# Reordered ranks, transposes, counts and first tile loads in a fused attention and expert kernel

### What does this kernel compute?

```python
# x: (16, 256, 128) f32; 16 heads of 8; 24 experts of width 512, top 2
x = x + attention(layernorm(x))     # low-rank q and kv, rotary parts added, softmax(q k / scale) v, then Wo
def ffn(x):                         # x = layernorm(x)
    scores = xt @ gate_w + gate_b
    topv, topi = jax.lax.top_k(scores, 2)
    gates = softmax(topv)
    for e in range(24):
        h = gelu(xt @ w1[e] + b1[e])
        out = out + cw[:, e:e + 1] * (h @ w2[e] + b2[e])   # cw: the gates of the two chosen experts, else 0
x = x + ffn(layernorm(x))
```

### Which lines change?

On TensorE the ranks of batch b-3 move from head 9, between its scores and the weighing of values, to the end of head 8, and the transposes of batch b-2 (`x2_turned`) from the same place in head 13 to the end of head 12. In SyncE's last step the first two tile loads are issued ahead of `load_weighed` instead of behind it. On VectorE `early_counts` runs at the head of each `h` and over heads 0 to 6 instead of 3 to 7; `late_counts` over tiles 17 to 19 instead of 16 to 19; and `next_rows` of batch 13 goes from before the tile pipeline into its first step.

```diff
--- before.py
+++ after.py
@@ -519,8 +519,8 @@
                 second_weights(slice(4, 6), b * H)
                 second_weights(slice(6, 8), b * H)
                 store_inverse(b - 1)
+                first_tiles()
                 load_weighed(b - 1)
-                first_tiles()
                 for k in range(FIRST_LOADS, AHEAD):
                     load_tile(Tile(0, k, 0))
                 store_weighed(b)
@@ -816,15 +816,6 @@
                     if g == 2 and turns(held, q):
                         turn_max(b, s, q)
 
-                    if h == 9 and held.route:
-                        after_turn(b, 3)
-                        rank(b - 3)
-                    if h == 13 and held.mix:
-                        if held.lead:
-                            after_turn(b + 1, 0)
-                        else:
-                            pe.wait_ge(table_done, 1)
-                        x2_turned(b - 2, s, pa)
                     if h == 1 and held.weigh:
                         for t in range(QT):
                             weigh(b - 1, 1 - s, NQ - 1, t)
@@ -853,12 +844,21 @@
                         if h == 4:
                             after_turn(b, 2)
                             project_out(b - 2, pa)
+                        elif h == 12:
+                            if held.lead:
+                                after_turn(b + 1, 0)
+                            else:
+                                pe.wait_ge(table_done, 1)
+                            x2_turned(b - 2, s, pa)
                         elif h == 14 and not held.lead:
                             gate(b - 2, pa)
                     if held.route:
                         if h == 0:
                             after_turn(b, 1)
                             gate(b - 3, pa)
+                        elif h == 8:
+                            after_turn(b, 3)
+                            rank(b - 3)
                     if not held.prepare and h in (8, 10, 12):
                         wait(pe, vst_done, NB)
                         keep_warm(2 + 3 * (h - 8) // 2, pb)
@@ -1372,23 +1372,26 @@
             def early_counts(h):
 
                 full = rk[(NB - 5) % 2][:, QT, :]
-                if h == 3:
+                if h == 0:
                     dve.wait_ge(rank_done, NB - 3)
                     link(nc.vector.tensor_tensor(count[:, 0, :], full, consts[:, C_BASE:C_BASE + NE], ALU.subtract))
                     link(nc.vector.tensor_copy(counti[:, :], count[:, 0, :]))
-                elif h == 4:
+                elif h == 1:
                     link(nc.vector.tensor_scalar(counti[:, :], counti[:, :], 7, None, ALU.arith_shift_right))
                     link(nc.vector.tensor_copy(count[:, 1, :], counti[:, :]))
-                elif h == 6:
+                elif h == 2:
                     sum_counts(count[:, 1, :])
                     pass_counts(C_PART)
-                elif h == 7:
+                elif h == 3:
                     weigh_counts(count[:, 1, :])
                     sum_places()
+                elif h == 4:
                     expert_place()
                     link(nc.vector.tensor_tensor(place_[:, 3:4], consts[:, C_PART:C_PART + 1], place_[:, 3:4], ALU.subtract))
+                elif h == 5:
                     first_place()
                     row_place()
+                elif h == 6:
                     bound_place()
                     assert links[0] == FIRST_PLAN
                 elif h == 11:
@@ -1433,6 +1436,8 @@
                 held = Held(b)
                 for h in range(H):
                     q, g = divmod(h, NG)
+                    if isinstance(b, int) and b == NB - 1:
+                        early_counts(h)
                     if isinstance(b, int) and b < 4 and h in (2, 5, 8):
                         m = 4 + 3 * b + h // 3
                         stats_x(m * QT, (m + 1) * QT)
@@ -1480,8 +1485,6 @@
                             sum_rows(b - 3)
                         elif h == 13:
                             place(b - 3, 1 - s)
-                    if isinstance(b, int) and b == NB - 1:
-                        early_counts(h)
 
             nc.vector.memset(one16[:, :], 1.0).then_inc(set_v, 1)
             nc.vector.memset(vm[0][:, :, :, :], 0.0).then_inc(set_v, 1)
@@ -1570,23 +1573,22 @@
             def late_counts(n):
 
                 after = rk[s][:, QT, :]
-                if n == 16:
+                if n == 17:
                     link(nc.vector.tensor_tensor(count[:, 0, :], after, consts[:, C_BASE:C_BASE + NE], ALU.subtract))
                     link(nc.vector.tensor_scalar(counti[:, :], count[:, 0, :], float(P - 1), None, ALU.add))
-                elif n == 17:
                     link(nc.vector.tensor_scalar(counti[:, :], counti[:, :], 7, None, ALU.arith_shift_right))
                     link(nc.vector.tensor_copy(count[:, 1, :], counti[:, :]))
                     link(nc.vector.tensor_tensor(left[:, 0, :], count[:, 1, :], taken[:, 0:NE], ALU.subtract))
+                elif n == 18:
                     link(nc.vector.tensor_tensor(left[:, 1, :], count[:, 1, :], taken[:, 1:NE + 1], ALU.subtract))
                     sum_counts(left[:, 0, :])
-                elif n == 18:
                     pass_counts(C_LATE)
                     weigh_counts(left[:, 1, :])
                     sum_places()
+                elif n == 19:
                     expert_place()
                     link(nc.vector.scalar_tensor_tensor(place_[:, 3:4], consts[:, C_LATE:C_LATE + 1], taken[:, 0:1], place_[:, 3:4],
                                                         ALU.add, ALU.subtract))
-                elif n == 19:
                     first_place()
                     row_place()
                     limit_place()
@@ -1602,6 +1604,7 @@
             def finish_attention(n):
 
                 if n == 0:
+                    next_rows(last - 2, s)
                     choose_rows(last - 2, s)
                     sum_rows(last - 2)
                     place(last - 2, s)
@@ -1655,7 +1658,6 @@
                     place(last, s)
                 elif n == 16:
                     limits()
-                    late_counts(n)
                 elif n == 22:
                     nc.vector.tensor_tensor(gtmp[:, 0, :], top_all[:, :, 1], top_all[:, :, 0], ALU.subtract).then_inc(gate_st, 1)
                 else:
@@ -1675,7 +1677,6 @@
             dve.wait_ge(pv_full, NB * H)
             take_tile(Tile(0, 0, 0))
             normalise_out(last - 1)
-            next_rows(last - 2, s)
             tile_pipeline(dve, tile_step)
```

### What did one profiled run look like?

One profiled execution on the slowest core, in us unless ns is written; L12 is line 12 of the kernel. 1 busy time (PEld: TensorE's weight loads), 2 busy tenths in 40 slices (PEclk: granted clock), 3 DMA queues, 4 the chain that ended last, 5 costly groups with the idle time before them and its releaser, 6 DMA issues.

```text
span 550.6 us, 16855 instructions
## 1 busy us (share of the span) xinstructions
PE 515.2 (94%) x4372; PEld 390.8 (71%) x4373; DVE 385.3 (70%) x1181; ACT 338.3 (61%) x877; POOL 338.0 (61%) x616
## 2 busy tenths in 40 slices
PE   8799989999999999999999996999999999999965
PEld 6565555666666666666666664899899999999932
DVE  7697786888888788878887863677555555555426
ACT  2237766777776777777766663565455555555634
POOL 5746645687777778777876443657655545555510
PEclk9899998999999999999999997999999999999997
DMA  7345674565557555655555276322222212221057
GB/s 241 111 146 154 191 209 110 178 193 154 151 148 198 142 176 157 186 156 162 169 175 159 87 231 206 99 60 71 69 76 68 58 52 64 65 62 49 2 187 272
DMA packets 64977, 74.95 MB, mean 136 GB/s; under 512 B 13666, under 2 KB 50283, under 8 KB 64800
## 3 DMA queue, kind: packets, MB, share of 16 engines
q1 hardware_dynamic: 58976, 63.73, 39.8%
q0 software_dynamic: 4864, 8.54, 4.7%
q10 hardware_dynamic: 1088, 2.10, 1.2%
HBM read 50.96 MB, written 24.54 MB: 137 GB/s over the span
## 4 chain that ended last, share of the span: by engine, by line
PE 61%; DMA 12%; DVE 10%; issue 7%; SPq 4%; POOL 1%; ACT 1%; DVEq 1%; ACTq 0%; POOLq 0%
PE s L965 13%; PE s L973 12%; PE s L668 8%; PE pv L706 7%; PE s L694 4%; DVE mx L1195 3%; DMA w<-mrow 3%; PE pb L731 2%; DMA few<-weighed_out 2%; PE pb L732 2%; DMA weighed_out<-weighed_sb 2%; PE pm L694 2%; SPq L461 1%; PE pv L747 1%; PE pb L726 1%
## 5 line engine op out<-in xcount | busy, mean ns | idle before, releaser
L1195 DVE TENSOR_REDUCE mx<-s 128x2 f32<-128x512 f32 x256 | 171.0, 683 | 50.5 <-PE s L668 47.4
L1170 ACT ACTIVATE pr<-s,wts 128x128 f32<-128x128 f32 x352 | 100.7, 369 | 81.6 <-PE s L965 81.5
L1912 POOL DMA_INDIRECT results<-pr,ridx x88 | 94.9, 1078 | 68.3 <-DVE pr L1370 45.8
L1014 ACT ACTIVATE pr<-s 128x512 f32<-128x512 f32 x176 | 102.4, 593 | 44.8 <-PE s L694 42.2
L668 PE MATMUL s<-w 72*128 72x256 bf16 x512 | 99.4, 275 | 3.9 <-DMA w<-parts_out 1.9
L973 PE MATMUL s<-w,pr 128*128 x704 | 93.6, 276 | 1.8 <-ACT pr L1170 1.8
L973 PEld LDWEIGHTS s<-w,pr 128*128 128x128 f32 x704 | 86.1, 193 | 2.4 <-issue 2.4
L1800 POOL DMA_INDIRECT dispatched<-pay,pos x64 | 64.7, 1010 | 33.3 <-DVE pos L1343 23.0
L668 PEld LDWEIGHTS s<-w 72*128 72x128 bf16 x512 | 39.4, 100 | 46.3 <-DVE mx L1195 19.3
L706 PE MATMUL pv<-pr,vm 128*32 128x256 f32 x1024 | 69.3, 389 | 0.5 <-ACT pr L1014 0.5
L694 PE MATMUL s<-w 75*128 75x256 bf16 x352 | 67.5, 273 | 0.7 <-DMA w<-mrow 0.7
(11 more groups left out here) (238 smaller groups left out, 860.9 us busy)
## 6 DMA issues: line engine op xcount, KB each, us to landing
w<-in_w SPq DMA_DIRECT2D x20, 512.0 KB, 4.8
w<-parts_out SPq DMA_DIRECT2D x32, 288.0 KB
w<-parts_out SPq DMA_DIRECT2D x96, 96.0 KB
parts_out<-qkp SPq DMA_DIRECT2D x16, 384.0 KB
tin<-dispatched SPq DMA_DIRECT2D x88, 66.0 KB, 1.8
weighed_out<-weighed_sb SPq DMA_DIRECT2D x16, 256.0 KB
w<-results SPq DMA_DIRECT2D x6, 512.0 KB, 7.7
outT<-weighed_out SPq DMA_DIRECT2D x16, 128.0 KB, 2.5
```

What stands on the lines that cost most here:

```text
L1014: nc.scalar.activation(pr[h // NG % 2][:, h % NG, :, :], score_banks[score_bank(h)][:, :, :], ACT.Exp, scale=SCALE).then_inc(exp_done, 1)
L1170: last = nc.scalar.activation(hT[t.pair][:, c, :], hps[t.pair][:, :, :].rearrange("p a s -> p (a s)")[:, c * P:(c + 1) * P], ACT.Gelu, bia ...
L1195: nc.vector.tensor_reduce(mx[j % 2][:, g, :], s1[h % 2][:, :, :], AX.X, ALU.max).then_inc(max_done, 1)
L1912: nc.gpsimd.indirect_dma_start(results, bass.IndirectOffsetOnAxis(ap=ridx[t.slot][:, 0:1], axis=0), yo[t.slot], None, bounds_check=TOPK * ...
```

### How long did it take before?

| | |
|---|---|
| median of 3 runs | 551.01 us (550.31 to 552.45) |
| profiled execution, its own time | 552.45 us |
| its span | 550.6 us |
| TensorE busy | 515.2 us (94%) |
| VectorE busy | 385.3 us (70%) |
| ScalarE busy | 338.3 us (61%) |
| GpSimd busy | 338.0 us (61%) |
| granted TensorE clock, mean | 0.981 |
| waits of TensorE, 60 to 290 us | 4.9 us |

### Faster or slower?

The edit cost 1.4% of the run time.

The changed kernel takes 559.29 us (median of 4 runs, 556.2 to 560.17) beside 550.66 us for the kernel before in the same comparison: a ratio of 1.0143 with a 95% interval of 1.0096 to 1.0192, which by the ratio is 7.9 us more (5.3 to 10.6). The profiled execution took 557.87 us, with a span of 556.0 us and a mean granted clock of 0.986 (before: 552.45, 550.6 and 0.981).

The account below looks back on a forecast made before the run. The prediction took TensorE as the limit in the attention steps, so that a stall added there adds to the time once a step. It summed 551.0 + 6 + 4 - 1.5 - 3.5 = 556 us, range 550 to 560.5.

Parts of the forecast that it names:

- the ranks: Attention steps, TensorE: ranks put before head 9's scores wait for `chosen`; about +0.3 us in 13 steps, +4 us.
- the transposes: Attention steps, TensorE: still can't start before 202.41, so head 13's scores move behind; about +0.45 us in 14 steps, +6 us.
- small waits of today: Attention steps: small waits hidden by the new stalls take back perhaps 1 to 2 us; -1.5 in the sum.
- the start of the tiles: After attention: first tile there by 334, projection moves from 341.68 to about 338.5; -3 us, -3.5 in the sum.
- the clock: Start of the tiles: perhaps -1 us more from the clock, beside -3 for the earlier projection.
- the counting: VectorE: counting moves earlier and later by fractions of a us; given nothing in the sum.

### Why was the prediction right, and where its sum was off?

The main cause is that both operations moved on TensorE, the transposes of the normalised rows and the ranks, were put in front of work that was ready, while their inputs weren't. TensorE was the limit there, with 4.9 us of waits between 60 and 290 us; in the changed kernel 9.9 us of waits stand ahead of the two operations in that stretch. With the transposes moved alone the kernel took 555.98 us and with the ranks moved alone 555.29 us, both beside 550.56 us; with the first tile loads moved alone it took 548.26 us. By the ratios that is +5.3, +4.5 and -2.3 us, together +7.5, and the whole change measured +7.9 us (5.3 to 10.6).

That it is the inputs, and not the new order, is shown for the step: with both moves kept and the inputs written earlier, the waits ahead of the transposes were gone, those ahead of the ranks were 0.4 us in all, and a step without other waits took 18.65 us, beside 18.59 before and 19.30 in the changed kernel. It is not shown for the whole time. That kernel took 556.30 us beside 549.70, a ratio of 1.0126 (1.0062 to 1.0191) that can't be told from the changed kernel's 1.0143. It had 4.4 us of waits for the rows of maxima instead of 1.9, and the early counts' wait in the last step; how they add up to the time stays open.

- The prediction said that the transposes can't start before ScalarE has written the second half of `pay`, so that head 13's scores (0.44 us) move behind the wait: +0.45 us a step, +6 us. Measured: a step grew from 18.59 to 19.01 us with this move alone, +0.42 us, and the whole by 5.3 us (3.6 to 6.9). Right.
- It said that the ranks wait for `chosen`, written behind head 7's maximum: +0.3 us a step, +4 us. Measured: 18.88 us a step with this move alone, +0.29 us, and 4.5 us (2.6 to 6.5) on the whole. Right.
- It took 1 to 2 us off, because small waits of today would hide in the new ones. This isn't settled. In a step without other waits nothing was hidden: the two moves together lengthened it by 0.71 us, which is the sum of the two alone. But TensorE's other waits between 60 and 290 us fell from 4.9 to 3.3 us in the changed kernel; that for the loads of `parts_out` (1.9 us) was gone, and that for the maxima's rows was 2.3 us where it had been 1.9. These waits come and go: with the tile loads moved alone, a change behind this stretch, they were 5.7 us.
- It gave the start of the tiles -3.5 us: -3 for an earlier projection and half of "perhaps -1" for the clock. The mechanism was right: the first tile no longer waits 4.7 us, and the projection does, for `sums` and `next_rows`; it came 4.76 us behind the end of attention where it had been 7.61. The size was off: the tile loads moved alone gave -2.3 us (-4.3 to -0.2), an interval that still holds -3.5. In that trace the projection came 5.76 us behind the end of attention, only 1.85 earlier; in the changed kernel it was 2.85 earlier, and a part of that belongs to the other moves, as with the transposes moved alone it already came at 6.53. The prediction had put the arrival of `sums` about 3.8 us behind its issue, and it took 4.93; and the granted clock was 0.50 from 338.5 to 345 us all the same, so the clock won hardly anything there.
- It gave the counting nothing. In the traces that is too little: the early counts put a wait of 1.70 us and a stretch at the lower clock (0.59 on the mean over 4 us, 1.00 with the counts put back) into the last step, which took 19.47 us from transposes to transposes and 17.71 with them put back; moved alone, they lengthened it from 16.53 to 19.93 us. In time they don't show: moved alone they measured 1.0005 of before (0.9976 to 1.0034), at most 1.9 us, and putting them back in the changed kernel brought no gain (560.66 us beside 549.70 us). Why the times don't follow the traces isn't known.

The sum came to 556 us, 3.3 us short of the 559.29 measured, though inside the range. With -1.5 at 0 and -3.5 at -2.3 it would be 551.0 + 6 + 4 - 2.3 = 558.7 us. But the intervals of the parts reach 1.6 to 2.1 us to either side, so these runs can't say how the 3.3 us are shared among what was taken back, the start of the tiles and the counts.

The spans of the two profiled executions differ by only 5.4 us, and not all of that is the change. The output projection (L767) is a stage that wasn't moved. It first starts at 76.51 us before and at 74.48 after, so 2.0 us of the difference were saved before the steps run evenly; in the six other profiles that point lay between 74.96 and 77.89 us. From there to its last start within attention it is 243.48 us before and 253.48 after, 10.0 us more, and from there to the end 2.6 us less.

### What carries over to other kernels?

Before an operation is moved earlier on an engine that runs its program in order, compare the time at which the engine would reach it with the end of its last input: if the input is later, what used to fill the time is pushed behind the wait, and that is paid again in every pass. Here a wait of 0.47 us ahead of the transposes cost 0.42 us a step, and one of 0.41 us ahead of the ranks 0.29 us. A wait taken away at the seam of two stages is worth only what lies between it and the next one; here 4.7 us of waiting for a tile turned into 2.8 us of waiting for `sums` and `next_rows`. And a wait that the profile puts down to "issue" may still be one for an input; the ends of the operands' producers tell.

### What did the runs show of the hardware that was not expected?

In these traces a short stretch with little to do was followed by the lower clock. In the changed kernel TensorE was busy for 0.30 of 2 us in the last step, at a granted clock of 1.00, and the granted clock of the next 4 us was 0.59 on the mean. With the early counts put back the gap in that step was 0.79 us instead of 1.70, and the clock stayed at 1.00. Columns are busy us and instructions of PE, PEld, DVE, ACT and POOL, the granted clock, the DMA share and GB/s; the last line is with the counts put back:

```profile
326.00:328.00 2.00, 0.30 (x4) 0.07 (x1) 1.93 (x10) 1.57 (x4) 0.75 (x3) 1.00 0.80 193
328.00:332.00 4.00, 4.00 (x28) 1.79 (x28) 2.25 (x17) 0.60 (x1) 2.90 (x9) 0.59 0.66 209
```

```profile
328.00:332.00 4.00, 3.21 (x34) 1.89 (x33) 3.76 (x22) 2.41 (x6) 2.32 (x7) 1.00 0.87 228
```

At the start of the tiles the changed kernel put the lower clock off and made it shorter, but didn't avoid it: the granted clock was under 1.00 in the stretches from 349 to 353 us, where it had been from 337 to 346 before. Behind the 4.7 us wait of the kernel before, the granted clock was 0.50, the lower level, and the first tile's eight matmuls (L965) took 2.08 us:

```profile
339.00:344.00 5.00, 4.76 (x22) 4.40 (x21) 2.97 (x13) 1.15 (x4) 1.46 (x2) 0.50 0.35 103
```

In the changed kernel the clock was still 1.00 there and they took 1.16 us; then came the wait of 2.8 us for the projection, the clock fell, and the second tile's eight took 1.91 us:

```profile
343.00:349.00 6.00, 2.84 (x33) 1.93 (x26) 2.62 (x12) 3.17 (x7) 1.28 (x3) 1.00 0.78 231
```

```profile
349.00:352.00 3.00, 2.84 (x16) 2.65 (x15) 1.34 (x5) 0.17 (x1) 1.55 (x2) 0.54 0.46 122
```

The Trainium skill (TensorE: Matmul & The Clock Gate, What's actually happening) says that the clock gate knows two levels, 1.2 and 2.4 GHz, and goes by how busy the array has been. The trace agrees: the 0.50 is the lower level, the 1.00 the upper, and 0.59 and 0.54 are means over both.
